# Self attention groups: the order of maximum, reciprocal and low parts on VectorE, and of the second exponentials and a copy on ScalarE

### Which function is being tuned?

```python
def _L1_attn_ref(x, wq, wk, wv, wo):
    NUM_HEADS = 32; NUM_KV_HEADS = 8; HEAD_DIM = 128
    B, S, H = x.shape                      # 2, 64, 1024
    g = NUM_HEADS // NUM_KV_HEADS          # 4 heads share a key head
    q = (x @ wq.T).reshape(B, S, NUM_KV_HEADS, g, HEAD_DIM)
    k = (x @ wk.T).reshape(B, S, NUM_KV_HEADS, HEAD_DIM)
    v = (x @ wv.T).reshape(B, S, NUM_KV_HEADS, HEAD_DIM)
    scores = einsum('bqgrd,bkgd->bgrqk', q, k) / sqrt(HEAD_DIM)
    probs = softmax(scores, axis=-1)
    out = einsum('bgrqk,bkgd->bqgrd', probs, v).reshape(B, S, NUM_HEADS * HEAD_DIM)
    return out @ wo.T
```

### What does the change do?

VectorE's and ScalarE's `groups` get another order. On VectorE the maximum runs one group further ahead, and in an iteration with a chunk the order is: first low part, maximum, reciprocal, the low half of the output, the three other low parts. Before it was: reciprocal, maximum, the low half of the output, four low parts. The low half is now that of group n - 1 instead of n - 2. On ScalarE the exponentials of a call's second group stand ahead of the copy of the projected values.

```diff
@@ ScalarE
             def groups(lo, hi, scale, name, values, outputs=()):
                 group_exp(lo, scale)
+                group_exp(lo + 1, scale)
                 proj_out(name, values)
                 for n in range(lo, hi):
-                    if n + 1 < hi:
+                    if lo < n < hi - 1:
                         group_exp(n + 1, scale)
                     if n > lo:
                         group_out(n - 1)
@@ VectorE
                 group_max(lo, mask, scale)
                 group_max(lo + 1, mask, scale)
                 group_recip(lo)
+                group_recip(lo + 1)
+                group_max(lo + 2, mask, scale)
                 for n in range(lo + 1, hi):
-                    group_recip(n)
+                    if outputs:
+                        split_low(outputs[n - lo - 1], 0, 1)
+                    if n + 2 < hi:
+                        group_max(n + 2, mask, scale)
                     if n + 1 < hi:
-                        group_max(n + 1, mask, scale)
+                        group_recip(n + 1)
                     if outputs:
-                        if n - 2 >= lo:
-                            group_low(n - 2)
-                        split_low(outputs[n - lo - 1])
+                        group_low(n - 1)
+                        split_low(outputs[n - lo - 1], 1, PARTS)
                 if outputs:
-                    group_low(hi - 2)
                     group_low(hi - 1)
                     split_low(outputs[-1])
```

### What did one profiled run look like?

How to read it: one execution, slowest core, us unless ns; L and a number is a source line. 1 busy time by engine, 2 the same in 40 slices (tenths; PEclk the granted TensorE clock), 3 DMA queues, 4 the chain that set the end, 5 groups by cost and what they waited for, 6 DMA issues and landing times.

```text
span 1311.1 us, 58644 instructions
## 1 busy us (share of the span) xinstructions
PE 1088.5 (83%) x26129; PEld 766.1 (58%) x26129; DVE 942.1 (72%) x2016; ACT 674.1 (51%) x1289; POOL 458.7 (35%) x496
## 2 busy tenths in 40 slices
PE   3999978688777768888899597888899989789785
PEld 1444434566566656777787244468667764587333
DVE  4679791588786777887988584578678766777674
ACT  0353103356444545667677113347577775566661
POOL 0175632486368625863433195200011110000000
PEclk9999999799898999999999898889999999899897
DMA  9030220101010101020001464368500009698450
GB/s 378 5 129 1 86 76 4 42 15 41 1 49 16 40 4 48 18 57 16 0 0 41 176 233 182 129 242 311 219 1 2 2 1 354 246 333 333 166 193 16
DMA packets 22758, 137.88 MB, mean 105 GB/s; under 512 B 4784, under 2 KB 9776, under 8 KB 15488
## 3 DMA queue, kind: packets, MB, share of 16 engines
q1 hardware_dynamic: 17328, 127.58, 26.3%
q0 software_dynamic: 5328, 8.95, 2.0%
HBM read 130.72 MB, written 5.80 MB: 104 GB/s over the span
## 4 chain that ended last, share of the span: by engine, by line
PE 46%; DVE 20%; issue 11%; POOL 9%; ACT 7%; DMA 5%; DVEq 0%; POOLq 0%; ACTq 0%
PE ps_s L784 6%; DMA ring<-in_wstream 4%; DVE ring L1874 4%; POOL sorted_d L484 4%; PE ps_pt L794 3%; PE ps_s L1139 3%; POOL arena L519 3%; PE ps_pt L806 3%; PE ps_vh L1183 2%; PE ps_o L1183 2%; DVE arena L1696 2%; PE ps_pt L1169 2%; PE ps_vh L649 2%; DVE rsum L1800 2%; PE ps_o L649 2%
## 5 line engine op out<-in xcount | busy, mean ns | idle before, releaser
L1326 ACT ACTIVATE arena<-ps_s 128x512 f32<-128x512 f32 x264 | 152.9, 595 | 57.4 <-PE ps_s L784 56.1
L784 PE MATMUL ps_s<-wph,arena 64*30 64x64 f16 (+1 forms) x11264 | 165.3, 210 | 15.9 <-issue 15.0
L1874 DVE SCALAR_TENSOR_TENSOR ring<-ring,keysT 128x1024 f16<-128x1024 f32 x108 | 124.9, 1220 | 58.8 <-ACT keysT L1393 58.8
L784 PEld LDWEIGHTS ps_s<-wph,arena 64*30 64x30 f16 x11264 | 138.9, 95 | 46.8 <-issue 43.3
L484 POOL DMA_INDIRECT sorted_d<-arena,rowidx x128 | 128.1, 1001 | 33.5 <-issue 32.3
L519 POOL TENSOR_TENSOR arena<-ring 128x480 f16<-128x480 f32 (+1 forms) x88 | 91.2, 1059 | 88.8 <-DVE arena L1806 86.0
L1393 ACT ACTIVATE keysT<-ring 128x1024 f16<-128x1024 f32 x108 | 105.1, 1047 | 29.7 <-DMA ring<-in_wstream 29.7
L519 POOL TENSOR_TENSOR arena<-arena 128x480 f16<-128x480 f32 (+1 forms) x88 | 89.8, 1041 | 84.2 <-DVE arena L1806 78.8
L794 PE MATMUL ps_pt<-ident,arena 128*128 128x128 f32 x352 | 60.8, 299 | 42.8 <-DVE arena L1806 22.2
L1346 ACT COPY arena<-ps_pt 128x256 f32<-128x256 f32 (+1 forms) x88 | 42.2, 480 | 90.9 <-PE ps_pt L806 90.8
L1800 DVE TENSOR_REDUCE rsum<-arena 128x16 f32<-128x480 f32 x88 | 57.1, 648 | 40.4 <-ACT arena L1333 40.3
(11 more groups left out here) (415 smaller groups left out, 2674.6 us busy)
## 6 DMA issues: line engine op xcount, KB each, us to landing
ring<-in_wstream SPq DMA_DIRECT2D x50, 2048.0 KB, 8.2
ring<-in_wstream SPq DMA_DIRECT2D x4, 1024.0 KB, 7.6
arena<-keys_d POOLq DMA_DIRECT2D x2, 2048.0 KB, 9.3
arena<-feat_d SPq DMA_DIRECT2D x10, 256.0 KB, 3.8
ring<-feat_d SPq DMA_DIRECT2D x10, 256.0 KB, 5.5
vals<-in_wstream SPq DMA_DIRECT2D x1, 2048.0 KB, 18.7
arena<-in_wstream SPq DMA_DIRECT2D x1, 2048.0 KB, 24.6
sorted_d<-arena,rowidx POOLq DMA_INDIRECT x128, 2.2
```

What stands on the lines that cost most here:

```text
L784: mm = nc.tensor.matmul(bank[32 * qd:32 * qd + TROWS, jj * O:(jj + 1) * O], xt[q, par, k, TROWS * a:TROWS * (a + 1)], wph[layer][q, k, hl, :],
L1326: nc.scalar.activation(y_sb[:, u % 2, 512 * i:512 * i + 512], y_bank[i % 2], ACT.Copy, scale=1.0 / WSCALE)\
L1874: V.scalar_tensor_tensor(low[:, q], raw[:, q], WSCALE, high[:, q], ALU.mult, ALU.subtract)\
```

### How fast was the old version?

| | |
|---|---|
| median of 3 executions | 1309.68 us (1305.51 to 1316.04) |
| profiled execution: its own time | 1312.93 us |
| profiled execution: span | 1311.1 us |
| granted TensorE clock, mean | 0.947 |
| busy: TensorE, VectorE, ScalarE, GpSimd | 83%, 72%, 51%, 35% |
| first call of the groups (4 groups) | its exponentials start at 800.41 us |
| second call of the groups (8 groups) | its exponentials start at 1207.08 us |

### Faster or slower?

Run time went down by 1.1%.

The changed kernel takes 1299.52 us (median of 9 runs, 1292.20 to 1305.57) against 1311.23 us before (9 runs, 1305.51 to 1316.04): ratio 0.9894, 95% interval 0.9871 to 0.9917. It is faster by 1.1%. The time lies in the range of the prediction, but the gain is larger than the 6.7 us it summed up, and the likeliest case, within 1%, was just missed.

The account below looks back on a forecast made before the run. It took TensorE's own work, 8.1 us an iteration, as the bound after the change. Terms: 8.2 - 1.4 - 0.9 + 0.8 = 6.7 us gained, 1309.7 to 1303.0 us; range 1297 to 1310 us.

Parts of the forecast that it names:

- the likeliest case: Whole kernel: a time within 1% of before, chance 0.89; faster by over 1% had 0.07, slower by over 1% 0.04.
- The ring of waits: Second self attention: low parts, maximum, exponentials, copies, first high part wait on each other through three engines, 9.84 us an iteration.
- a group ahead: VectorE's groups: the maximum comes a group ahead, so exponentials run while VectorE writes the last three low parts.
- The new ring: Iteration after the change: copy, high part, low part, maximum and reciprocal, GpSimd's product, with handovers some 6.5 us.
- 8.1 us an iteration: TensorE's own work in an iteration, from 32.78 us in 40 us; longer than the new ring.
- 1.65: Iterations with chunks: each 1.65 us less, to 8.2 us; five times, 8.2 us.
- VectorE's work at 7.2 us: VectorE in one iteration: its work, 7.2 us, fits within TensorE's 8.1 us.
- The cost of the clock: First chunk's products: half clock after a wait, with no slack left to hide it, costs 1.4 us.
- The opening: Second call's start: early second exponentials delay the copy TensorE waits for, earlier reciprocal gives part back; 0.9 us cost.
- The first call: Groups without chunks: ends about 0.8 us earlier, an estimate.
- The last chunks: Last three chunks: TensorE's own work, which only shifts, with no gain.
- The rival: VectorE's queue: maximum waits for transposes, holds reciprocal and parts back about 1 us a round; 1314 us, no own chance.

### Why was the prediction right in direction and half in size?

The main cause of the measured gain: in the second self attention VectorE's maximum and reciprocal moved from behind four low parts to behind one, and an iteration fell from 9.84 us to TensorE's own 7.37 us (6.47 without scores). From the fourth group's transposes to the eighth's that is 39.36 to 27.69 us, 11.67 us of the 13.24 us that the second call gained. With VectorE's half of the change alone this stretch is also 27.69 us; with ScalarE's half alone the iteration stays at 9.84 us; with the maximum behind three parts it is 8.65 us.

**The ring of waits was right.** The prediction followed the chain low parts, maximum, exponentials, copies, first high part through three engines and held that the move makes it shorter than TensorE's work. With the maximum behind three parts instead of four the iteration was 8.65 us, 1.19 us under 9.84 us, about the 1.16 us of one part, as the ring says. Its remark that the maximum also runs "a group ahead" means less than it sounds: the maximum of a group and the reciprocal of the group before it stood side by side before too. They changed places, and the number of low parts ahead of both fell from four to one. The new ring, put at 6.5 us, was never the limit; the runs show only that it is shorter than 7.21 us, the period of a kernel whose VectorE was never idle.

**The step that failed is the size of TensorE's own work: 8.1 us an iteration was 7.37 us.** It was read as TensorE's busy time in a window of before, 32.78 us in 40 us. Two things blow that number up. First, matmuls overlap: in the kernel after, the 24 products of a chunk show as 0.38 us each but start 0.216 us apart, and the end of the last one of each stretch counts as busy. One iteration of before at full clock shows the excess (window, length, busy us with counts of PE, PEld, DVE, ACT and POOL, granted clock, DMA share, GB/s):

```profile
1232.60:1242.40 9.80, 7.72 (x40) 3.92 (x39) 6.70 (x10) 6.36 (x14) 1.04 (x1) 1.00 0.71 268
...
1240.00:1250.00 10.00, 7.92 (x30) 3.40 (x30) 6.90 (x10) 6.40 (x14) 1.04 (x1) 0.83 0.47 188
```

7.72 us busy for work that later took 7.37. Second, as the other row shows, part of the 40 us ran at a granted clock of 0.83, a mixture of 1.2 and 2.4 GHz, so the average held slow matmuls; after, from 1230 to 1275 us TensorE is never idle and the granted clock is 1.00. Also, the last two of the five iterations have no scores, which the timeline showed and the sum left out. The four iterations from the fourth group's transposes on were put at 6.6 us less (four times 1.65) and gave 11.67 us: 5.1 us of the roughly 6.5 us by which the sum fell short. The Trainium skill, page "Perfetto Trace Analysis", section "Identifying the Most-Contended Engine", warns that the matmul busy share is no good measure of how close a kernel is to its limit, because pipelined instructions look smaller in the trace. The trace agrees with the warning, as the spacing of starts gave the floor and busy time didn't, but not with the direction: here they looked larger, 7.72 us for 7.37. The Trainium skill's page "TensorE: Matmul & The Clock Gate", section "Back-to-back issue gap", gives N/2.4 + 2.5 ns as the gap of an isolated matmul, 215.8 ns for 512 columns, and about 131 ns for a sustained stream. The 24 products from 1239.67 to 1244.86 us are a stream and are 216 ns apart, so the measurement here goes with the first figure and not with the second.

**What the limit is now.** With VectorE's low parts replaced by short copies, the iterations stay at 7.37 us; with a third of TensorE's products for a chunk left out VectorE is never idle and repeats every 7.21 us. So TensorE sets the pace and VectorE stands 0.16 us behind it. The prediction had VectorE's work at 7.2 us. That this meets 7.21 is luck: in the kernel before, VectorE's iteration was 9.84 us with 3.03 us idle, 6.81 us of work, and the rest came by a low part that the new order made 0.49 us longer (told in the last section), which the prediction did not name.

**The cost of the clock was under-sized.** The prediction took 1.4 us for the first chunk's products at half clock. The interval from the third group's transposes to the fourth's is 9.98 us, 2.61 us above 7.37: the products took 7.32 us instead of 5.19 and the transposes 0.91 instead of 0.43, in windows with a granted clock of 0.53 and 0.79 after TensorE had waited 3.81 us. In the kernel before, that slow stretch lay inside the ring's waiting: this interval was 9.84 us, like the later ones. The interval as a whole is 0.14 us longer than before, where about 0.25 us less had been forecast (1.65 less 1.4).

**The opening: +0.9 us forecast, -0.62 us measured.** The prediction had ScalarE's early second exponentials, some 1.6 us, delay the copy that TensorE waits for, and took part of it back for the earlier reciprocal. ScalarE's half alone costs 1.27 us, but VectorE's half alone gives 1.61 us (13.67 against 15.28 us). By the order of the program, that is the reciprocal of the third group, which now comes three low parts earlier, behind one more maximum. The sum took too little of that.

**The first call: -0.8 us forecast, +0.22 us measured.** From its first transposes to TensorE's first product behind its last ones it takes 10.83 us instead of 10.61. Some waits went, but TensorE's clock fell earlier. The kernel after runs 2.5 us ahead there; 5 us at the end of the call, first before, then after:

```profile
815.00:820.00 5.00, 2.80 (x21) 2.22 (x22) 1.03 (x3) 2.96 (x12) 2.55 (x4) 1.00 0.01 3
```

```profile
815.00:820.00 5.00, 4.33 (x14) 3.15 (x15) 0.00 (x0) 1.75 (x3) 4.71 (x6) 0.50 0.00 0
```

One set of eight output products took 1.97 us there instead of 1.09. With VectorE's half alone it was 1.97 us too and the stretch 10.82 us, with ScalarE's half alone 1.09 us and 10.36 us. What brings the clock down earlier was not tried by itself.

**The last chunks: 0 forecast, -1.09 us measured.** Before, the low half of the seventh group's output stood behind the four low parts of the seventh chunk, and TensorE waited 0.86 us for it in the middle of the last three chunks (timelines of before: start us, us, instruction, idle before it and its releaser):

```profile
1278.38 0.68 DVE L1927 TENSOR_TENSOR arena<-ps_o,arena 128x512 f16<-128x512 f32 x1
```

```profile
1279.12 0.39 PE L1040 MATMUL ps_vh<-keysT,arena 128*128 128x512 f16 x1 [0.86 <-DVE arena L1927]
```

Now it is written ahead of three of the four parts and the wait has gone. From the eighth group's transposes to the next layer norm it is 19.62 us with VectorE's half alone too, and with ScalarE's half alone 20.71 us, with the same wait of 0.86 us. So this wait is 0.86 us of the 1.09; the rest is open. "The last three chunks are TensorE's own work" held only nearly.

**The rival lost.** It was that VectorE's maximum, now ahead of the reciprocal, waits for the transposes and holds the parts back about 1 us a round. In the second call's iterations after, VectorE's maximum has no idle time before it; only once, in the opening, it waits 2.02 us for transposes, and the opening is still shorter.

### What carries over to other kernels?

Where a loop's period is longer than any engine's work in it, find the ring of waits and ask what each engine does inside it that nobody on the ring needs yet; bulk work that can be cut into pieces belongs behind the short operation that releases the others. Here the new period was the largest of the engines' own works, and TensorE's was the spacing of starts at full clock, scores, transposes and all, not busy time over a window. Compare landmarks of the stretch that the change touches: single runs of kernels that differ only in the two calls began the second call anywhere from 1201.72 to 1211.74 us, more than most of the differences looked for.

### What did the runs show of the hardware?

A low part that meets GpSimd's product takes longer. In the trace after (start us, us, instruction), GpSimd's product and the first of the three parts behind the reciprocal:

```profile
1237.04 1.04 POOL L584 TENSOR_TENSOR arena<-arena,gsum 128x512 f32<-128x512 f32 x1 [7.99 <-DVE gsum L1923]
```

```profile
1237.45 1.71 DVE L1875 SCALAR_TENSOR_TENSOR ring<-ring,keysT 128x1024 f16<-128x1024 f32 x1
```

1.71 us instead of the median 1.22 us, 0.49 us more, with 0.63 us of the product still to run when the part starts; GpSimd's 1.04 us is unchanged. Before, the product ran beside VectorE's mask and maximum, and no low part of this shape took longer than 1.23 us. The Trainium skill, page "SBUF — State Buffer", section "Who interferes with whom", states that a VectorE instruction with two SBUF inputs contends with a GpSimd instruction that reads SBUF, through a shared read port, and that the later one waits. Sign and order agree with the trace; the delay is somewhat shorter than a full block until GpSimd's recorded end. Here it cost nothing, since TensorE set the pace by 0.16 us, but it is why VectorE is nearly full after the move: the four parts of an iteration took 4.63 us before and 5.11 us in the kernel with a third of TensorE's products left out, where VectorE never waits.
